# A vision tower's second attention on one core: another order of work on every engine, and loads by head of 49 rows in place of 64

## The diff under test

The steps of the second attention are put in another order on SyncE, VectorE, ScalarE, GpSimd and TensorE; no step is added or left out. The gather of tile t + 4 goes ahead of `residual_rows(t + 2)` on GpSimd. Attention on tile 0 starts after tile 1's root in place of tile 2's; in the first three passes the next tile's stream (`combine`, `new_rows`, projection, bias) comes at the end of the pass. From pass 3 on it is spread inside the pass. `finish_stream` and `final_rows` run a pass later, and the transposes and copies of the probabilities come before those of the results. The loads by head take 49 rows in place of 64, and the values' loads are split in two calls, by image.

```diff
--- before.py
+++ after.py
@@ -536,7 +536,7 @@
             def head_rows(t, im, n):
 
                 flat = qkv_flat[t, n, im, :]
-                return bass.AP(flat.tensor, flat.offset, [[HD, SLOT], [S * HD, HEADS], [1, HD]])
+                return bass.AP(flat.tensor, flat.offset, [[HD, S], [S * HD, HEADS], [1, HD]])
 
             def load_queries_and_keys(t):
                 sp.wait_ge(qkv_stored, 16 * (t + 1))
@@ -544,17 +544,16 @@
                     sp.wait_ge(qk_turned, t - 1)
                 for im in range(2):
                     for n in range(2):
-                        sp.dma_start(QK_rows[t % 2][SLOT * im:SLOT * im + SLOT, n, :].rearrange("q (h d) -> q h d", d=HD),
+                        sp.dma_start(QK_rows[t % 2][SLOT * im:SLOT * im + S, n, :].rearrange("q (h d) -> q h d", d=HD),
                                      head_rows(t, im, n)).then_inc(qk_loaded[t % 2], 16)
 
-            def load_values(t):
+            def load_values(t, im):
                 if t >= 2:
                     sp.wait_ge(attended1, t - 1)
-                for im in range(2):
-                    rows = head_rows(t, im, 2).rearrange("q (h o) d -> q h o d", o=2)
-                    for o in range(2):
-                        sp.dma_start(VB[t % 2][SLOT * o:SLOT * o + SLOT, im, :, (HD + 1) * o:(HD + 1) * o + HD],
-                                     rows[:, :, o, :]).then_inc(v_loaded[t % 2], 16)
+                rows = head_rows(t, im, 2).rearrange("q (h o) d -> q h o d", o=2)
+                for o in range(2):
+                    sp.dma_start(VB[t % 2][SLOT * o:SLOT * o + S, im, :, (HD + 1) * o:(HD + 1) * o + HD],
+                                 rows[:, :, o, :]).then_inc(v_loaded[t % 2], 16)
 
             def move_results(t):
                 sp.wait_ge(cx1_ready, t + 1)
@@ -570,18 +569,28 @@
                     sp.dma_start(CX_rows[t % 2][SLOT * im:SLOT * im + S, :],
                                  ctx_flat[t, im, :].rearrange("(q f) -> q f", f=D)).then_inc(cx1_loaded[t % 2], 16)
 
-            for t in range(2):
+            def store_and_load(t):
                 store_qkv(t)
                 load_queries_and_keys(t)
-                load_values(t)
-            for t in range(TILES):
+                for im in range(2):
+                    load_values(t, im)
+
+            for t in range(2):
+                store_and_load(t)
+            for t in range(3):
+                move_results(t)
+                load_results(t)
+                store_and_load(t + 2)
+            for t in range(3, TILES):
                 if t + 2 < TILES:
                     store_qkv(t + 2)
                     load_queries_and_keys(t + 2)
                 move_results(t)
                 if t + 2 < TILES:
-                    load_values(t + 2)
+                    load_values(t + 2, 0)
                 load_results(t)
+                if t + 2 < TILES:
+                    load_values(t + 2, 1)
 
             def next_w1(e, u):
                 sp.wait_ge(down1_split, e - 1)
@@ -956,32 +965,41 @@
             def statistics_of_stream(t):
                 moments_of(H[:, t, :], stats_n, moments_n, var_n)
 
-            for t in range(2):
+            def new_stream(t):
                 combine(t)
                 statistics_of_stream(t)
-                new_rows(t)
-                add_qkv_bias(t)
-            combine(2)
-            statistics_of_stream(2)
-            new_rows(2)
-            for t in range(TILES + 1):
+
+            new_stream(0)
+            new_rows(0)
+            add_qkv_bias(0)
+            new_stream(1)
+            new_rows(1)
+            for t in range(TILES + 2):
                 if t < TILES:
                     key_pairs(t)
+                if 3 <= t < TILES - 2:
+                    new_rows(t + 2)
+                if t < TILES:
                     shift_scores(t)
-                if t + 2 < TILES:
+                if t == 0:
+                    add_qkv_bias(1)
+                if t >= 2:
+                    finish_stream(t - 2)
+                    final_rows(t - 2)
+                if 3 <= t < TILES - 2:
                     add_qkv_bias(t + 2)
-                if t + 3 < TILES:
-                    combine(t + 3)
-                    statistics_of_stream(t + 3)
-                if t >= 1:
+                if 3 <= t < TILES - 3:
+                    new_stream(t + 3)
+                if 1 <= t <= TILES:
                     add_residual(t - 1)
-                if t + 3 < TILES:
-                    new_rows(t + 3)
                 if t < TILES:
                     scale_heads(t)
-                if t >= 1:
-                    finish_stream(t - 1)
-                    final_rows(t - 1)
+                if t < 3:
+                    new_stream(t + 2)
+                    new_rows(t + 2)
+                    add_qkv_bias(t + 2)
+                if t == 2:
+                    new_stream(5)
 
             ve.wait_ge(sig_ready, 1)
             steps.do(nc.vector.tensor_tensor(choice[:], sig1[:], spread(corr[:], TILES), ALU.add))
@@ -1210,31 +1228,37 @@
                 act.wait_ge(logits_ready, t + 1)
                 nc.scalar.copy(logits1[:, t, :], psum[:, 7, D:D + E1]).then_inc(logits_copied, 1)
 
-            for t in range(2):
-                root_of(t, var_n, moments_n, dev_n, root_n)
-                copy_rows(t)
-            root_of(2, var_n, moments_n, dev_n, root_n)
+            root_of(0, var_n, moments_n, dev_n, root_n)
+            copy_rows(0)
+            root_of(1, var_n, moments_n, dev_n, root_n)
             load_table(ACT.Exp)
             for t in range(TILES + 2):
                 if t < TILES:
                     copy_queries(t)
-                if t + 2 < TILES:
+                if t == 0:
+                    copy_rows(1)
+                if 3 <= t < TILES - 2:
                     copy_rows(t + 2)
                 if t < TILES:
                     exponentials1(t)
+                    load_table(ACT.Sqrt)
+                if t >= 2:
+                    root_of(t - 2, var_h, moments_h, dev_h, root_h)
+                if t < TILES:
+                    copy_probs1(t)
                 if 1 <= t <= TILES:
                     copy_results(t - 1)
-                if t < TILES:
-                    copy_probs1(t)
                 if t >= 2:
                     copy_final_rows(t - 2)
-                if t < TILES:
-                    load_table(ACT.Sqrt)
-                if t + 3 < TILES:
+                if 3 <= t < TILES - 3:
                     root_of(t + 3, var_n, moments_n, dev_n, root_n)
                 if 1 <= t <= TILES:
                     root_of(t - 1, var_z, moments_z, dev_z, root_z)
-                    root_of(t - 1, var_h, moments_h, dev_h, root_h)
+                if t < 3:
+                    root_of(t + 2, var_n, moments_n, dev_n, root_n)
+                    copy_rows(t + 2)
+                if t == 2:
+                    root_of(5, var_n, moments_n, dev_n, root_n)
                 if t + 1 < TILES:
                     load_table(ACT.Exp)
             act.wait_ge(logits_copied, TILES)
@@ -1359,12 +1383,12 @@
                 residual_rows(t)
                 gather(t + 2)
             for t in range(TILES + 2):
+                if t + 4 < TILES:
+                    gather(t + 4)
                 if t + 2 < TILES:
                     residual_rows(t + 2)
                 if t >= 2:
                     split_rows(t - 2)
-                if t + 4 < TILES:
-                    gather(t + 4)
                 if t >= TILES:
                     split_weights(t - TILES, 0, t - TILES, False)
             with pool.Fori(0, (E1 - 2) // 2) as i:
@@ -1627,30 +1651,33 @@
                 product(psum[:, 7, D:D + E1], [(CXT[t % 2][:, f, :], router_w[:, f, :]) for f in range(KD)]
                         ).then_inc(logits_ready, 1)
 
-            for t in range(2):
-                turn_rows1(t)
-                project_rows(t)
+            turn_rows1(0)
+            project_rows(0)
             for t in range(TILES + 2):
                 if t < TILES:
                     turn_queries_and_keys(t)
-                if t + 2 < TILES:
+                    score_pairs(t)
+                if t == 0:
+                    turn_rows1(1)
+                    project_rows(1)
+                if 3 <= t < TILES - 2:
                     turn_rows1(t + 2)
-                if t < TILES:
-                    score_pairs(t)
-                if t + 2 < TILES:
                     project_rows(t + 2)
-                if 1 <= t <= TILES:
-                    turn_results(t - 1)
                 if t < TILES:
                     turn_probs1(t)
                 if 1 <= t <= TILES:
-                    project_results(t - 1)
+                    turn_results(t - 1)
                 if t >= 2:
                     turn_final_rows(t - 2)
+                if 1 <= t <= TILES:
+                    project_results(t - 1)
                 if t < TILES:
                     attend(t)
```

(3 more changed lines are left out.)

## The program it belongs to

```python
h = tok(x)                                    # patches -> tokens, D = 256
h = h + attn0(layernorm(h))                   # causal, rotary, 16 heads of 16
h = h + moe0(layernorm(h))                    # 32 experts, top 8 of them per token
h = h + attn1(layernorm(h))                   # the second attention
h = h + moe1(layernorm(h))                    # 8 experts, top 2, and a shared one

def attn1(x):                                 # 16 heads of 16
    Q, K, V = x @ wq + bq, x @ wk + bk, x @ wv + bv
    Q, K, V = (a.reshape(B * H, S, D) for a in (Q, K, V))   # plain reshape: a "head" is a run of S * 16 numbers of an image
    attn = softmax(einsum('bqd,bkd->bqk', Q, K) / sqrt(D))
    ctx = einsum('bqk,bkd->bqd', attn, V).reshape(B, S, E)
    out = ctx @ wo + bo + x
    return layernorm(out) * gamma + beta
```

## The kernel as it stood

| what | before |
|---|---|
| time, median of 3 (us) | 616.23 (615.11 to 619.21) |
| profiled execution: time, span (us) | 616.51, 614.7 |
| TensorE matmul busy, us (share) | 418.7 (68%) |
| VectorE busy | 393.0 (64%) |
| ScalarE busy | 242.1 (39%) |
| GpSimd busy | 253.5 (41%) |
| DMA packets, and those under 512 B | 102236, 69278 |
| moved, mean rate | 82.96 MB, 135 GB/s |
| mean granted TensorE clock (1 is full) | 0.806 |

### Profiler output for the unedited kernel

How to read it: one execution, slowest core, us unless ns; L and a number is a source line. 1 busy time by engine, 2 the same in 40 slices (tenths; PEclk the granted TensorE clock), 3 DMA queues, 4 the chain that set the end, 5 groups by cost and what they waited for, 6 DMA issues and landing times.

```text
span 614.7 us, 9797 instructions
## 1 busy us (share of the span) xinstructions
PE 418.7 (68%) x3137; PEld 353.5 (58%) x3137; DVE 393.0 (64%) x959; ACT 242.1 (39%) x458; POOL 253.5 (41%) x245
## 2 busy tenths in 40 slices
PE   4858877797450799999994244555665444579992
PEld 3746645675240699999993112334443443479992
DVE  3658787787842399999995245766656443644542
ACT  0223413342331388888882002344342442422230
POOL 0001653456565355554441788554451101524420
PEclk9879778987755699999997567777775676689997
DMA  8940125311011489999984256655453411133201
GB/s 300 410 168 27 53 72 173 120 52 52 34 65 54 150 282 304 319 319 316 326 278 148 76 109 118 120 102 85 89 105 36 65 15 13 53 132 104 103 0 52
DMA packets 102236, 82.96 MB, mean 135 GB/s; under 512 B 69278, under 2 KB 74942, under 8 KB 102078
## 3 DMA queue, kind: packets, MB, share of 16 engines
q1 hardware_dynamic: 96062, 69.72, 38.4%
q0 software_dynamic: 6144, 12.87, 7.0%
HBM read 56.54 MB, written 29.94 MB: 141 GB/s over the span
## 4 chain that ended last, share of the span: by engine, by line
PE 44%; DVE 26%; issue 10%; DMA 7%; POOL 6%; ACT 4%; SPq 1%; DVEq 0%; POOLq 0%; ACTq 0%
PE psum L1379 35%; POOL spare L1312 4%; DVE H L879 4%; PE psum L1671 4%; PE psum L1497 2%; PE psum L1390 2%; DMA spare<-expert_results,slots 1%; ACT L1178 1%; DVE y_rows L821 1%; DMA ctx_flat<-CX 1%; DMA tok_b<-in_tok_b 1%; DVE N_low L826 1%; DVE stats L651 1%; DVE work L813 1%; DVE work L812 1%
## 5 line engine op out<-in xcount | busy, mean ns | idle before, releaser
L1282 POOL DMA_INDIRECT expert_rows<-row,slots x64 | 70.7, 1105 | 76.9 <-DVE slots L765 46.2
L1297 POOL TENSOR_TENSOR w_low<-gu_w,w_high 128x768 fp32r<-128x768 f32 x32 | 59.3, 1855 | 62.9 <-ACT w_high L1125 62.9
L1379 PE MATMUL psum<-N_high,w_high 128*128 128x256 f32 (+1 forms) x264 | 83.5, 316 | 1.8 <-POOL N_low L1330 1.1
L1379 PE MATMUL psum<-N_low,w_high 128*128 128x256 f32 (+1 forms) x264 | 80.6, 305 | 0.0
L1379 PE MATMUL psum<-N_high,w_low 128*128 128x256 f32 (+1 forms) x264 | 80.1, 304 | 0.0
L1312 POOL DMA_INDIRECT spare<-expert_results,slots x64 | 66.1, 1032 | 31.6 <-issue 18.2
L1379 PEld LDWEIGHTS psum<-N_high,w_high 128*128 128x128 f32 x264 | 51.6, 196 | 2.5 <-issue 2.4
L1379 PEld LDWEIGHTS psum<-N_low,w_high 128*128 128x128 f32 x264 | 51.7, 196 | 0.0
L1379 PEld LDWEIGHTS psum<-N_high,w_low 128*128 128x128 f32 x264 | 51.6, 195 | 0.0
L1379 PE MATMUL psum<-room,QK 32*64 32x98 f32 (+1 forms) x320 | 26.0, 445 | 27.9 <-ACT QK L1186 27.9
L879 DVE SCALAR_TENSOR_TENSOR H<-spare,weights,H 128x256 f32<-128x256 f32 x64 | 32.1, 501 | 18.0 <-DMA spare<-expert_results,slots 16.3
(11 more groups left out here) (208 smaller groups left out, 1089.4 us busy)
## 6 DMA issues: line engine op xcount, KB each, us to landing
gu_w<-in_gu_w SPq DMA_DIRECT2D x32, 384.0 KB, 4.2
expert_rows<-zeros SPq DMA_DIRECT2D x2, 4096.0 KB, 22.4
dn_w<-in_dn_w SPq DMA_DIRECT2D x32, 256.0 KB, 3.3
xrows<-expert_rows SPq DMA_DIRECT2D x32, 256.0 KB, 3.7
expert_results<-y_rows SPq DMA_DIRECT2D x32, 256.0 KB, 3.6
gu_w<-in_w SPq DMA_DIRECT2D x9, 384.0 KB, 3.0
room<-comb_flat SPq DMA_DIRECT2D x4, 784.0 KB, 4.6
patches<-in_patches SPq DMA_DIRECT2D x8, 384.0 KB, 3.0
```

The source lines that it names most:

```text
L1282: pool.indirect_dma_start(table, bass.IndirectOffsetOnAxis(ap=slots[:, t, k:k + 1], axis=0), row[t % 2][:], None, bounds_check=E0 * CAP - ...
L1297: nc.gpsimd.tensor_tensor(gu_low[u][:], gu_w[u][:].rearrange("p k n -> p (k n)"), gu_high[u][:].bitcast(F32), ALU.subtract).then_inc(gu_lo ...
L1379: mm = nc.tensor.matmul(dst, a, b, start=(n == 0), stop=(n == len(terms) - 1))
```

## Forecast, written ahead of the run

It took a 20.0 us cycle, closed by the gather waiting behind residual_rows, to bound the steady tiles. Terms of 14, 14 and 1 us less against 19 to 24 more gave 4 to 10 less, taken as 5: 611 us, range 601 to 619.

## On the chip

Run time went up by 2.2%.

| what | before | after |
|---|---|---|
| time, median of 4 (us) | 617.72 (615.11 to 619.67) | 632.07 (625.08 to 634.15) |
| profiled execution: time, span (us) | 616.51, 614.7 | 634.15, 632.3 |
| mean granted TensorE clock | 0.806 | 0.780 |
| DMA packets, and those under 512 B | 102236, 69278 | 90140, 57182 |

The ratio is 1.0215, 95% interval 1.012 to 1.031: the change made the kernel slower by about 2%.

The account below looks back on a forecast made before the run.

Parts of the forecast that it names:

- the serial passes: Tiles 0 to 2, preparation in line behind attention: 21.5 us each plus 5 for the sixth combine, 70 us against 50.7.
- The earlier start: First scores no longer wait for the third combine: queries of tile 0 copied at 364 instead of 378.69, 14 us earlier.
- Passes 3 and 4: Tiles 3 and 4 of the second attention: cycle falls to 17 us, against 20.0, with the gather ahead of residual_rows.
- the gather behind residual_rows: On GpSimd, residual_rows waits for VectorE's z_ready, so the gather behind it comes late and ends the 20.0 us cycle.
- Passes 5 and 6: Tiles 5 and 6: 10 to 13 us against about 15 each, probabilities no longer queueing behind the results' round trip.
- The loads of 49 rows: Loads by head take 23% of their packets away, but almost no wait ends on them: 1 us less.
- The sum: 14 and 14 us less, 19 to 24 more, 1 less: 4 to 10 us less, worded as first to last query copy.
- The prediction's way to the other side: Serial tiles take 25 us rather than 21.5 each, through table loads between root and exponentials: then 621 us.

## Looking back

### Why the prediction was wrong

**The measured outcome and its cause.** The kernel became slower by 14.4 us of median (ratio 1.0215, 1.012 to 1.031), because the new order runs the first three passes of the second attention (a pass is one tile's, counted from the copy of its queries on ScalarE to the next tile's) in series: the next tile's combine, rows, projection and bias start only when the attention of the pass is done, so VectorE and TensorE wait for each other in turn (in pass 1 TensorE 6.83 us while VectorE combines, VectorE 5.64 us while TensorE projects). From the first to the fourth copy of queries it took 82.7 us, before 50.8. With this start alone undone, the kernel took 607.67 us, 24 us less than the changed kernel and 1.6% less than the kernel before, and these passes 47.4 us. With the start left serial and TensorE's clock held up by matmuls that nothing reads, they still took 72.2.

**The step that failed.** The prediction priced the serial passes by adding up durations read from overlapped ones: 21.5 us each, and 5 more for the sixth combine at the end of the third, 70 us in all. They took 24.4, 24.9 and 33.4. The mechanism was named and its sign was right; this term of the sum was 12.7 us too small. The trace of the changed kernel shows about 11 of the 12.7 us in three places.

First, 4.6 us are TensorE's clock, as differences of the durations that follow. In pass 1 the transposes of the probabilities, the results' projection and the products with the values stand on the chain; they took 1.97, 2.08 and 1.93 us, and before the change, in the timeline's pass 1:

```profile
399.61 1.04 PE L1591 MATMUL psum<-const,PR 128*128 128x128 f32 x8
400.48 1.03 PE L1379 MATMUL psum<-wo,CXT 128*128 128x256 f32 x4
401.75 1.13 PE L1379 MATMUL psum<-VB,PRT 128*64 128x34 f32 x32 [0.24 <-ACT PRT L1194]
```

In pass 2, where the last two stand on it, these took 2.08 and 1.93 us again. While the steps of pass 1 ran, the granted clock was 0.50, the lower of its two levels (1.2 of 2.4 GHz), and TensorE had waited 6.84, 1.13 and 3.04 us between its bursts before. With the added matmuls in the waits, the same steps ran at the upper level, 1.00. The two windows, of the changed kernel and of the one with added matmuls (the granted clock is the third figure from the end):

```profile
399.90:407.40 7.50, 6.33 (x46) 4.96 (x46) 1.09 (x4) 3.13 (x6) 0.00 (x0) 0.50 0.44 42
```

```profile
392.00:396.90 4.90, 3.51 (x47) 2.85 (x47) 0.78 (x2) 2.64 (x4) 2.42 (x3) 1.00 0.58 89
```

The Trainium skill says the same in general (TensorE: Matmul & The Clock Gate, HAM oscillation — how this bites in real kernels): waits between bursts of matmuls put the clock back to its lower level. By that rule the serial passes would lose the clock in their waits; the trace agrees, with the numbers above.

Second, 2.7 us are an order within pass 0. Its probabilities are ready at 375.53, but TensorE's list has the projection of tile 1 (4.74 us) ahead of their transposes, which start at 378.21.

Third, 3.7 us are the end of pass 2. From the bias to the next queries it took 8.7 us in place of the 5 (444.89 to 453.57). The sixth combine took 6.01 us in place of 4.12, all of it in its last step, which ran beside residual_rows on GpSimd. Behind it the root and a table load of 1.28 us stand on the chain; in the two passes before, this load ran beside the projection. The chain of waits of the changed kernel, then its timeline:

```profile
447.92 0.50 DVE H L888
448.44 2.39 DVE H L888
```

```profile
448.80 0.73 POOL L1346 TENSOR_TENSOR residual<-N,bo 128x256 f32<-128x256 f32 x1
449.48 0.72 POOL L1347 TENSOR_TENSOR H<-H,beta 128x256 f32<-128x256 f32 x1
450.16 0.88 POOL L1354 TENSOR_TENSOR N_low<-CXT,N_high 128x98 fp32r<-128x98 f32 x2
...
452.16 1.28 ACT L1196 ACT_TABLE_LOAD   x1
```

The 10.5 us that the added matmuls gave back are therefore not the same as what the clock took. They raised the clock over these passes to 0.90, above the 0.74 of before. By the two traces some 4.4 us of them lie in the steps above and 3.6 in the next tiles' projections, which ran faster than priced (2.85, 4.54 and 2.85 us; the price had 4.54 for each). Another 1.9 us are the sixth combine: it took 4.16 us there, with GpSimd's instructions behind it and not beside it.

**The earlier start.** Predicted 14 us earlier, measured 12.3, counted from the first gather. Right.

**Passes 3 and 4.** Predicted 17 us against 20.0, measured 16.1 and 16.6. The size was right, the reason only in part. The prediction read the gather behind residual_rows as what ends the cycle, though the combine at 457.90 had waited only 1.57 us for it. Moved ahead alone, the gather saved 0.5% of the time (ratio 0.995, 0.9912 to 0.9989), since a second chain of 19.3 us stood right behind it: projection, bias, combine, finish_stream, root, table load, next queries. The whole new order took it away; it also runs finish_stream a pass later, but this move was not run alone.

**Passes 5 and 6, and the last one.** Predicted 10 to 13 us against 15 each, measured 14.6 and 14.7; and from the last copy of queries to the last CX it took 12.0 us, before 10.2. Here the sum counted a gain that was not there. It freed the probabilities from waiting behind the results' trip through memory, but other waits close these passes (timeline of the changed kernel):

```profile
488.67 5.24 PE L1403 MATMUL psum<-wqkv,NT 128*128 128x512 f32 x8 [0.46 <-ACT NT L1200]
493.75 1.04 PE L1615 MATMUL psum<-const,PR 128*128 128x128 f32 x8
...
507.74 0.69 PE L1632 MATMUL psum<-const,y_rows 128*128 128x128 f32 x2 [0.50 <-DMA y_rows<-ctx_flat]
```

In pass 5 the probabilities are ready at 490.58 and wait for the projection of tile 7. In pass 6 the results' trip still ends last: CX of tile 5 is written at 499.33, its rows are back for TensorE's transposes at 507.74, its residual row Z is made at 511.00, and the next copy of queries follows the root of that row at 515.59.

**The loads of 49 rows.** Predicted 1 us less. Alone they gave 0.998 of before (0.9944 to 1.0012), which can't be told from nothing.

**The sum.** 14 and 14 less against 19 to 24 more became, in the profiles, 12.3 and 6.5 less against 31.9 more. So the serial passes lost 8 to 13 us more than the sum had, and about 9 us of its gains did not come. One line of the sum was also worded wrongly: by its own terms it is the last copy of queries that comes 5 to 10 us earlier, while the stretch from the first to the last copy grows by 4 to 9 us. That stretch grew from 121.0 to 144.7 us. The prediction's way to the other side, 25 us for each serial tile, came about for the first two passes, but not through table loads as it said: there they ran beside the projection, at 389.43 and 415.24, and only at the end of the third pass did one stand on the chain.

### What to carry to other kernels

Starting the first tile earlier by putting the next tile's preparation behind it trades one gain at the start for a loss in every pass until the overlap is back: here 12 us for 32. Price a serial chain with the engine's durations as they are when it idles between the steps, not with those of the overlapped passes, and follow it through each engine's list for what stands ahead. And before moving what closes a cycle, look for the next chain: here it was 0.7 to 2.0 us shorter, and the move alone gave half a per cent.

### What the runs showed of the hardware

TensorE's clock could be bought with work of no use: with 48 more matmuls in passes 0 to 2 (96 more in the trace, 382 against 286, since it has two records for each), the granted clock of these passes rose from 0.64 to 0.90 and the kernel was about 10 us faster in the median.

One VectorE step with two inputs from on-chip memory took 2.39 us in place of 0.50 while GpSimd ran its elementwise instructions one behind the other from 448.80 to 451.04. In the kernel with added matmuls these instructions came behind the combine, and its last step took 0.50 us (chain of waits, then timeline):

```profile
435.13 0.50 DVE H L888
```

```profile
436.79 0.73 POOL L1346 TENSOR_TENSOR residual<-N,bo 128x256 f32<-128x256 f32 x1
```

The Trainium skill has a rule for this pair (SBUF — State Buffer, SBUF: two separate sides): a VectorE instruction with two such inputs and a GpSimd instruction that reads this memory share a port pair as an exclusive lock, and the one that comes second waits. By that rule the step would have waited if GpSimd came first. The length of the step fits that, its recorded start, at 448.44 and so ahead of GpSimd's, does not by itself; so the lock is a likely cause and not a shown one.
